# x and y in one run per partition and transfer, and two waits of SyncE moved

### What does this kernel compute?

```python
xn = layernorm(x)
# attention: 16 query heads, 4 key/value heads, head size 64, window of 16 tokens back
q, k, v = xn @ wq.T, xn @ wk.T, xn @ wv.T
q, k = rmsnorm(q) * q_norm_w, rmsnorm(k) * k_norm_w          # per head
attn = softmax(q @ k.T / 8 + alibi, masked to the window) @ v @ wo.T
# channel mix: xp is xn of the token before
xr, xk = mu_r * xn + (1 - mu_r) * xp, mu_k * xn + (1 - mu_k) * xp
ffn = sigmoid(xr @ W_r.T) * (square(relu(xk @ W_k.T)) @ W_v.T)
y = x + attn + ffn
```

### What does the change do?

In DRAM x is laid out so that each transfer reads one run per partition: one tensor for the eight first pieces (2 KB a partition and piece, before two rows of 1 KB), one for the 16 preceding tokens (512 bytes a partition, before eight rows of 64), and one for the tiles (8 KB and 4 KB a partition, before four and two rows of 2 KB). y is written as 2 KB a partition, before two rows of 1 KB, and put in order on the host. SyncE's wait for the norms' rows to be stored stands two slots after the store and no longer right behind it, so the loads of two slots are issued between; the rows are read back at k = 21 and 27 and no longer at 19 and 25. VectorE's second scaling of queries stands at k = 31, before at 30.

```diff
--- before.py
+++ after.py
@@ -92,8 +92,12 @@
 def build_program():
     nc = bass.Bass("TRN2", target_bir_lowering=False)
     inp = lambda name, shape: nc.dram_tensor(name, shape, F32, kind="ExternalInput").ap()
-    xin = inp("xin", [D, HALO + CORE_T])
-    yout = nc.dram_tensor("yout", [D, CORE_T], F32, kind="ExternalOutput").ap()
+
+
+    xt = inp("xt", [NT, 128, NCH * TILE])
+    x0 = inp("x0", [128, 2 * NCH * 256])
+    xh = inp("xh", [128, NCH * HALO])
+    yout = nc.dram_tensor("yout", [NT, 128, 4 * 2 * 2 * 256], F32, kind="ExternalOutput").ap()
     w_raw = inp("w_raw", [NB * 4 * 128, 1024])
     w_sum = nc.dram_tensor("w_sum", [NB * 4 * 128, 1024], F32, kind="Internal").ap()
 
@@ -175,8 +179,6 @@
     XH3 = chunks(xhbuf, HALO)
     XHSQ3 = chunks(xhsq, HALO)
     KHSQ3 = chunks(khsq, HALO)
-    xin3 = xin.rearrange("(c p) t -> p c t", p=128)
-    yout3 = yout.rearrange("(c p) t -> p c t", p=128)
     SRC = {"xn": XN, "xk": XK3, "xr": XR3, "ka": KA}
     KNORM = [ptbuf, pbuf[1]]
     stat = pbuf[0][:, 0:512]
@@ -248,7 +250,7 @@
             for i in range(8):
                 c, h = 2 * (i % 4), i // 4
                 SY.dma_start(out=X3[:, c:c + 2, 256 * h:256 * h + 256],
-                             in_=xin3[:, c:c + 2, HALO + 256 * h:HALO + 256 * h + 256]).then_inc(d_x0[i], 16)
+                             in_=x0[:, 512 * i:512 * i + 512].rearrange("p (c t) -> p c t", c=2)).then_inc(d_x0[i], 16)
 
             def load(o):
                 t, j, s = o // SLOTS, (o % SLOTS) // SEG, o % SEG
@@ -288,7 +290,6 @@
             def store_norms(t, a):
                 SY.wait_ge(v_rrows, 2 * t + a + 1)
                 SY.dma_start(out=rr_dram[a].rearrange("g r t -> (g r) t"), in_=rows).then_inc(d_rr, 16)
-                SY.wait_ge(d_rr, 32 * t + 16 * a + 16)
 
             def load_k_norms(t):
                 if t > 0:
@@ -316,7 +317,7 @@
                     SY.wait_ge(v_last, 1)
                 else:
                     SY.wait_ge(g_stage, 3 * (4 * t + j - J_V) + {(1, 1): 1, (1, 0): 2, (0, 1): 3}[m, n])
-                SY.dma_start(out=yout3[:, c:c + 2, TILE * t + 256 * n:TILE * t + 256 * n + 256],
+                SY.dma_start(out=yout[t, :, 512 * (c + n):512 * (c + n) + 512].rearrange("p (c t) -> p c t", c=2),
                              in_=R3[:, c:c + 2, 256 * n:256 * n + 256]).then_inc(d_y, 16)
 
             load(0)
@@ -349,12 +350,17 @@
                             store_sum(b, 4)
                     if 9 + g < SLOTS * NT and 9 + g != 7:
                         load(9 + g)
+
                     if k == 19:
                         store_norms(t, 0)
+                    if k == 21:
+                        SY.wait_ge(d_rr, 32 * t + 16)
                         load_q_norms(t, 0)
                         load_k_norms(t)
                     if k == 25:
                         store_norms(t, 1)
+                    if k == 27:
+                        SY.wait_ge(d_rr, 32 * t + 32)
                         load_q_norms(t, 1)
                     if k == 1 and t > 0:
                         store_y(t - 1, J_O + 1, 1, 0)
@@ -363,15 +369,13 @@
                     if k == 4 and t + 1 < NT:
                         SY.wait_ge(v_xn, 2 * t + 4)
                         for half in range(2):
-                            SY.dma_start(out=X3[:, 4 * half:4 * half + 4, :],
-                                         in_=xin3[:, 4 * half:4 * half + 4,
-                                                  HALO + TILE * (t + 1):HALO + TILE * (t + 2)]).then_inc(d_x[half], 16)
+                            SY.dma_start(out=xbuf[:, 2048 * half:2048 * half + 2048],
+                                         in_=xt[t + 1, :, 2048 * half:2048 * half + 2048]).then_inc(d_x[half], 16)
                     if k == 49:
                         SY.wait_ge(t_seg, SLOTS * t + 49)
                         for c in (0, 4, 2, 6):
-                            SY.dma_start(out=XR3[:, c:c + 2, :],
-                                         in_=xin3[:, c:c + 2, HALO + TILE * t:HALO + TILE * (t + 1)]
-                                         ).then_inc(d_xres[c % 4 // 2], 16)
+                            SY.dma_start(out=xrbuf[:, TILE * c:TILE * c + 2 * TILE],
+                                         in_=xt[t, :, TILE * c:TILE * c + 2 * TILE]).then_inc(d_xres[c % 4 // 2], 16)
 
                     for j in (J_O, J_O + 1):
                         for s, m, n in ((2, 0, 0), (4, 1, 1), (5, 1, 0), (6, 0, 1)):
@@ -924,8 +928,8 @@
                         for c in range(2):
                             V.scalar_tensor_tensor(K3[:, c, HALO:KW], K3[:, c, HALO:KW], knw[:, 0:1],
                                                    KNORM[c][:, :], op0=ALU.mult, op1=ALU.mult).then_inc(v_app, 1)
-                    if k in (27, 30):
-                        a = (27, 30).index(k)
+                    if k in (27, 31):
+                        a = (27, 31).index(k)
                         V.wait_ge(d_qn[a], 64 * (t + 1))
                         for c in ((0, 1, 4, 5), (2, 3, 6, 7))[a]:
                             V.scalar_tensor_tensor(q_chunk(c), q_chunk(c), qnw[:, 0:1], by_block(R3[:, c, :]),
@@ -1006,7 +1010,7 @@
                 S.wait_ge(v_var, t + 2)
                 S.activation(XK3[:, 1, :], XK3[:, 1, :], AF.Sqrt, bias=EPS_LN).then_inc(s_std, 1)
 
-            S.dma_start(out=XH3, in_=xin3[:, :, 0:HALO]).then_inc(d_xh, 16)
+            S.dma_start(out=xhbuf[:, :], in_=xh[:, :]).then_inc(d_xh, 16)
             S.dma_start(out=scal[:, :], in_=c_scal[:, :]).then_inc(d_scal, 16)
 
             def square_quarter(h, i):
@@ -1146,6 +1150,12 @@
     return nc
 
 
+def _tokens(yout):
+
+    v = np.asarray(yout).reshape(NT, 128, 4, 2, 2, 256)
+    return v.transpose(0, 3, 5, 2, 4, 1).reshape(CORE_T, D)
+
+
 _NC_CACHE = [None]
 
 
@@ -1190,8 +1200,12 @@
                 [np.zeros((D, HALO), dtype=np.float32), xt[:, :CORE_T]], axis=1)
         else:
             xcore = xt[:, CORE_T - HALO: 2 * CORE_T]
+        xc = xcore.reshape(NCH, 128, HALO + CORE_T).transpose(1, 0, 2)
+        tiles = xc[:, :, HALO:].reshape(128, NCH, NT, TILE)
         in_maps.append({
-            "xin": np.ascontiguousarray(xcore), "w_raw": w_raw,
+            "xt": f32c(tiles.transpose(2, 0, 1, 3).reshape(NT, 128, NCH * TILE)),
+            "x0": f32c(tiles[:, :, 0, :].reshape(128, NCH, 2, 256).transpose(0, 2, 1, 3).reshape(128, -1)),
+            "xh": f32c(xc[:, :, 0:HALO].reshape(128, NCH * HALO)), "w_raw": w_raw,
             "c_ident": cn["ident"], "c_mask0": mask0 if h == 0 else mask, "c_mask": mask,
             "c_sel": cn["sel"], "c_blk": cn["blk"],
             "c_qnw": qnw, "c_knw": knw, "c_mur": mur, "c_muk": muk, "c_scal": scal,
@@ -1205,5 +1219,5 @@
     y = np.empty((B, L, D), dtype=np.float32)
     for c in range(8):
         b, h = c // 2, c % 2
-        y[b, h * CORE_T:(h + 1) * CORE_T, :] = res.results[c]["yout"].T
+        y[b, h * CORE_T:(h + 1) * CORE_T, :] = _tokens(res.results[c]["yout"])
     return y
```

### Where does the old version spend its time?

The page is one execution under the profiler, slowest core; times in us unless marked ns, Lnnn a source line. Parts: engine busy times, 40 slices in busy tenths (PEclk is TensorE's granted clock), DMA queues, the critical chain, the costliest instruction groups (busy, mean ns, idle before and its releaser), DMA issues.

```text
span 1199.4 us, 18580 instructions; the slowest of 8 cores (1188.7 to 1199.4 us)
## 1 busy us (share of the span) xinstructions
PE 1175.6 (98%) x6818; PEld 999.2 (83%) x6818; DVE 637.9 (53%) x765; ACT 262.0 (22%) x365; POOL 132.2 (11%) x83
## 2 busy tenths in 40 slices
PE   6999899999999999999999999999999999999998
PEld 4888778887888888888888888888888888888887
DVE  5857476778841445555762255565555244534241
ACT  2021235310001125440001123532000122353100
POOL 0000000043310000004420000003422000000231
PEclk9999999999999999999999999999999999999999
DMA  6575764644884663354667466345466448446441
GB/s 179 166 264 111 206 237 145 220 146 149 252 249 140 177 226 125 123 196 142 177 183 234 137 196 208 127 136 181 149 185 193 140 137 243 147 127 206 133 150 53
DMA packets 73943, 206.85 MB, mean 172 GB/s; under 512 B 8960, under 2 KB 19712, under 8 KB 73856
## 3 DMA queue, kind: packets, MB, share of 16 engines
q1 hardware_dynamic: 72672, 205.61, 55.4%
q10 hardware_dynamic: 1184, 0.07, 0.1%
HBM read 172.09 MB, written 33.55 MB: 171 GB/s over the span
## 4 chain that ended last, share of the span: by engine, by line
PE 90%; DMA 3%; DVE 2%; DVEq 2%; SPq 1%; issue 1%; ACT 0%; ACTq 0%
PE psC L450 35%; PE psA L450 23%; PE psB L450 23%; DMA ring<-w_raw 2%; PE psZ L490 2%; PE psX L468 2%; PE psY L478 1%; PE psX L523 1%; DVEq L874 1%; PE psZ L496 1%; DMA xbuf<-xin 1%; SPq L298 1%; SPq L286 0%; PE psY L523 0%; PE psZ L523 0%
## 5 line engine op out<-in xcount | busy, mean ns | idle before, releaser
L450 PE MATMUL psC<-t,ring 128*128 128x256 f32 x2064 | 468.9, 380 | 5.0 <-DVE ring L625 2.7
L450 PEld LDWEIGHTS psC<-t,ring 128*128 128x128 f32 x2064 | 389.3, 190 | 65.1 <-issue 13.6
L450 PE MATMUL psB<-t,ring 128*128 128x256 f32 x688 | 156.8, 381 | 0.0
L450 PEld LDWEIGHTS psB<-t,ring 128*128 128x128 f32 x688 | 129.4, 190 | 21.2 <-issue 4.0
L450 PE MATMUL psA<-xnbuf,ring 128*128 128x256 f32 x608 | 137.9, 380 | 0.0
L450 PEld LDWEIGHTS psA<-xnbuf,ring 128*128 128x128 f32 x608 | 114.6, 190 | 15.8 <-issue 0.7
L972 ACT COPY s1buf<-psA 128x512 f32<-128x512 f32 x43 | 25.2, 585 | 432.6 <-PE psA L450 361.8
L744 DVE TENSOR_TENSOR c22buf<-s1buf,psC 128x512 f32<-128x512 f32 x43 | 29.6, 688 | 143.4 <-PE psC L450 143.0
L1123 POOL TENSOR_TENSOR rbuf<-rbuf,xrbuf 128x512 f32<-128x512 f32 x8 | 10.1, 1266 | 851.7 <-DVE rbuf L737 851.7
L732 DVE TENSOR_TENSOR u2buf<-s1buf,psC 128x512 f32<-128x512 f32 x43 | 29.6, 688 | 133.2 <-PE psC L450 131.1
L450 PE MATMUL psB<-xnbuf,ring 128*128 128x256 f32 x304 | 68.7, 379 | 0.0
(11 more groups left out here) (187 smaller groups left out, 1236.3 us busy)
## 6 DMA issues: line engine op xcount, KB each, us to landing
ring<-w_raw SPq DMA_DIRECT2D x132, 512.0 KB, 3.9
ring<-w_sum SPq DMA_DIRECT2D x132, 512.0 KB, 3.7
w_sum<-ring SPq DMA_DIRECT2D x44, 512.0 KB, 4.5
rbuf<-rr SPq DMA_DIRECT2D x32, 256.0 KB, 6.7
xrbuf<-xin SPq DMA_DIRECT2D x16, 512.0 KB, 7.3
yout<-rbuf SPq DMA_DIRECT2D x32, 256.0 KB, 4.2
xbuf<-xin SPq DMA_DIRECT2D x6, 1024.0 KB, 9.9
aux<-w_raw SPq DMA_DIRECT2D x11, 512.0 KB, 6.1
```

Source lines behind the costliest of these rows:

```text
L450: mm = T.matmul(out, w[:, 256 * ch + 128 * co: 256 * ch + 128 * co + 128], mov[ch], start=(s in (0, 1, 4) and ch == 0 and co == 0), stop=( ...
```

### How fast was the old version?

| | us |
|---|---|
| time, median of 3 runs (lowest to highest) | 1200.21 (1199.88 to 1200.31) |
| the profiled execution: its time, and its span on core 5, the slowest | 1200.98, 1199.4 |
| spans of cores 0 to 7 | 1188.7, 1193.1, 1194.7, 1189.6, 1189.8, 1199.4, 1188.8, 1194.8 |
| TensorE busy, core 5 | 1175.6 (98%) |
| VectorE, ScalarE, GpSimd busy, core 5 | 637.9, 262.0, 132.2 |
| mean share of the DMA engines busy, queue of SyncE | 55.4% |

### What happened to the run time?

Run time stayed within half a per cent, down by 0.2%.

The changed kernel takes 1198.47 us (median of 20 runs) against 1200.29 us of the kernel before (20 runs): ratio 0.998, 95% interval [0.9972, 0.9989]. The forecast was 1191.2 us, in 1187.5 to 1197 us. Every ratio here, and each time of a kernel that reads other rows at full clock, is of executions in which no die ran at a lowered clock; the medians beside the ratios, of 7 to 21 executions, include the few others, which moves them by under 1 us.

A forecast was written before the change was run, and what follows sets the result against it. TensorE was taken to bound the kernel, busy 1175.6 of 1199.4 us; only idle time before matmuls on core 5 could go: 1200.2 - 4 - 5 = 1191.2 us, 1187.5 to 1197 us in 8 of 10 cases.

The forecast's parts named there:

- the start: Before TensorE's first matmuls on core 5: the 10.2 us wait falls to core 0's 6.4 us, about 4 us less.
- the norms of the first tile: First tile, core 5: four TensorE waits between 135 and 171 us, 6.4 us together, shrink to about 1: 5 us less.
- SyncE's wait makes the loads late: First tile: SyncE's 44.1 us of waits for norms' rows delay weight loads, then VectorE's operand sums; TensorE pays 6.4 us.
- The sum: Whole kernel on core 5: both gains add, 1200.2 - 4 - 5 = 1191.2 us.
- The way to the other side: All four tiles: later norms delay VectorE's last query scaling before first scores, 3 us each, 1206 us; slower 0.03.
- two slots of slack: Second norms' reading: even when moved later, it still has two slots to spare, so no loss was counted.

### Why was the prediction right or wrong?

The direction was right and the size was not: 9 us were forecast (4 from the start and 5 from the norms of the first tile), and 1.8 us came.

**The main cause.** The stage of the first tile in which the norms are made, stored and read back (from the first norm product on the queries to the first scores) kept its loss, and the forecast took its cause from the wrong place. Of each pair of neighbouring cores one ends 3 to 10 us after the other. On the slowest of these late cores the stage took 60.3 us before and 60.5 after, where cores that wait for nothing in it need 54.2: TensorE waited 5.6 us in it before, and 2.4 + 1.9 + 1.5 = 5.8 us after. These waits come from the reads that spread a row of norms over 64 partitions: while they ran the DMA engines were 0.84 and 0.90 busy at 134 and 77 GB/s, and the weights on which VectorE waits landed 10.1 us after issue. With the reads unchanged in number, bytes and place, but each partition reading a row of its own, the loads landed in 5.5 us, the stage took 54.2 us on all eight cores and the changed kernel 1190.8 to 1192.1 us, 7 us under 1198.47 (by the ratios to the kernel before on each chip, 0.9921 and 0.998, 0.6% or 7 us).

**The step that failed: SyncE's wait makes the loads late.** The prediction read the 44.1 us that SyncE waited for the rows, and a chain that ran through the loads behind it, as cause and effect, and put 5 of TensorE's 6.4 us down to it. The wait did go, all of it, and TensorE's waits in the stage stayed. The trace of the kernel before spoke against it already: the load of that chain ahead of TensorE's longest wait in the stage was issued at 123.63 us, before SyncE's longest wait of 11.2 us began at 124.8, and took 11.76 us to land; the loads that did stand behind the two waits in the stage are issued 10 and 11 us sooner after the change, and TensorE waits as long. In the kernel before, with only the rows of those reads exchanged, SyncE still stood 32.7 us behind the stores (5.9 us at the longest, where it had been 11.2), and TensorE didn't wait in that stage on any core. Issuing the reads from GpSimd, so that SyncE neither waited nor issued them, left 2.6, 1.7 and 1.5 us of waits and 1199.28 us. The loads weren't held back by their queue's wait; they were slow behind and beside reads that kept the DMA engines busy.

**The start was right in kind and nearly in size, but its gain didn't all reach the end.** Forecast was that the first wait on the slowest core falls by 4 us to the level of the fast cores: it fell from 10.2 to 6.5 us, with the sixteen preceding tokens landing after 3.6 us and not 7.4. What it is worth is read where the stage loses nothing: with the reads' rows exchanged in both, the kernel before took 1194.2 to 1194.5 us and the changed one 1190.8 to 1192.6, so 2 to 3 us. That 1,024 pieces of 64 bytes are slow is also what the Trainium skill says in "DMA: Bandwidth & Descriptors", section "Specifications", where 512 bytes is the least for full rate; the trace agrees in the direction, as over the eight cores they landed after 3.5 to 7.4 us and the pieces of 512 bytes after 2.8 to 3.6. The pieces of x changed with them, and no run sets the two apart.

**The sum was wrong in adding.** The layout alone took 1198.14 us and the move of the norms alone 1198.66 us (ratios 0.9982 and 0.9983); both together 0.998. A late core that starts sooner comes to the same stage, and loses there: the four late cores spent 57.0, 56.5, 60.3 and 57.4 us in it before and 57.0, 59.9, 61.3 and 60.5 after, a single profile each. On the two slowest cores after, a wait of 2.2 to 2.4 us was also followed by a granted clock of 0.50 of full speed, and one segment took 5.4 us for 3.62, 1.8 us more. This was no single case: over the executions behind the ratios the slowest core's mean granted clock averages 0.9981 with both parts, 0.9992 with the layout alone, 0.9996 with the norms alone and 0.9993 before. That the two cores of a pair hinder each other more when they come to the stage together is a guess that fits; no run sets them apart.

**The way to the other side** (the second reading of norms, now two slots later, makes the first scores late) is seen in part. The two slots of slack that the forecast counted on weren't there on the slowest cores: on one of them the last read landed 12.96 us after its issue, and the wait before the first scores was 1.4 us before and is 2.4 to 2.8 us after on the two slowest cores, in the first tile alone. With each partition reading a row of its own it is gone, at the same slots. It isn't slower in sum. (The forecast's 1206 us for that way is 1200.2 + 12 less all 6.4 us of waits; with the 5 us that it counted on, it would be 1207.)

What stays open is why only the pair is slow: 64 partitions that read one row of x, and just-written rows that are read by one partition each, are both fast (1191.1 to 1191.7 and 1190.8 to 1192.1 us). Open too is why it is slow on late cores alone: in the changed kernel the early neighbour of the slowest core made the same reads, its loads landed after 6.4 us, and its stage took 55.1 us.

### What carries over to other kernels?

A queue that waits long is a suspect, not a cause: look whether the late transfer was issued before or behind the wait, and ask whether it would land sooner without it, by the busy share and the GB/s of the DMA engines in that stretch. Engines that are 0.9 busy at a quarter of the rate of their neighbours point to the transfers themselves; an exchange of what those transfers read, with all else kept, then shows it or not. Two gains that lie in front of one bottleneck are not to be added up, and where every pair of cores has an early and a late one, it is the late one whose waits are the time.

### What did the runs show of the hardware that was not expected?

- Reading one just-written DRAM row of 2 KB into 64 partitions was slow in a busy stretch of a late core (77 GB/s at 0.90 busy) and slowed other transfers of the core: loads of 512 KB landed after 10.1 us, and after 5.5 us when each partition read its own row of the same tensor. The same one-row read of x did no such harm: loads landed after 5.8 us.
- A wait of 2.4 us of TensorE, close behind two of 1.5 and 1.9 us, was followed by a granted clock of 0.50 from 152 to 155 us; on another core of the same execution one wait of 2.24 us, the first in 80 us, was followed by 0.50 from 138 to 140 us. In the kernel before, core 5 with waits of 2.7, 1.5 and 1.4 us in that stage showed a clock of 1.00.
- On a chip with a mean granted clock of 0.92 (0.81 to 1.00 in windows of 5 us) the kernel before took 1286.58 us and the changed kernel with one row of x for 64 partitions 1287.11: what took 0.8% off at full clock took nothing off there. Why isn't shown.
